# Moving the second last gated layer forward, splitting the last one into four chunks, and giving TensorE constant products in the tail

### Which function is being tuned?

```python
x = x + memory_layer(layernorm(x))     # two fast-weight memories and a neural one, scanned over the rows
x = x + gated(layernorm(x))            # the gated layer, first time
x = x + block(layernorm(x))            # block: y = y + attention(ln(y)); y = y + mlp(ln(y)), mlp with exact gelu
x = x + gated(layernorm(x))            # the gated layer, second time

def gated(x):                          # I = 352 hidden columns
    gate = fp4_linear(x, w_gate)
    y = fp4_linear(x, w_up)
    h = silu(gate) * y
    return fp4_linear(h, w_down)

def fp4_linear(x, w):                  # both operands in blocks of 16: scale = max|x| / 6, values on the grid
    xq = fp4_quant_dequant(x)          # 0, 0.5, 1, 1.5, 2, 3, 4, 6
    wq = fp4_quant_dequant(w)
    return einsum('bsk,nk->bsn', xq, wq)
```

### Which lines change?

- Layer 6 (`PENULT`) moves up: its input is quantized within step 28, gate and up run in steps 29 and 30, SiLU and `product` in step 30, `scales`, `scaled` and the first half's `to_grid` in step 31. Layer 5 (`QUICK`) turns its hidden rows one piece earlier.
- In the tail, layer 6's `turn_hidden` and `down` stand between the pieces of the last MLP and no longer behind it. VectorE does all of half 0 (sum with the MLP, statistics, quantized input) before it turns to half 1. The two residual sums move from VectorE to GpSimd.
- Layer 7's hidden rows go through `product`, `scales`, `scaled`, `to_grid` and `rescaled` in four chunks of 128 rows, where they went in two of 256.
- ScalarE runs a one-column Gelu in step 31 and a one-column SiLU behind the last Gelu (`table_of`).
- TensorE multiplies the identity with a weight into unused PSUM 14 times (`filler`), once in step 31 and 13 times in the tail, 512 or 256 columns each.

```diff
-FRONT = {1: -3, 2: 3, 3: 9, 4: 15, 5: 21, 6: 28}
-BACK = {1: 3, 2: 9, 3: 15, 4: 21, 5: 28, 6: 34}
+FRONT = {1: -3, 2: 3, 3: 9, 4: 15, 5: 21}
+BACK = {1: 3, 2: 9, 3: 15, 4: 21, 5: 28}
+PFRONT = 28
 NFFN = 2 * B
+PENULT = NFFN - 2
+QUICK = NFFN - 3
+def back_pieces(p, spots):
+    for f in BACK:
+        for spot in spots:
+            k = 4 * (p - BACK[f]) + spot - (0 if f == QUICK else 1)
+            if 0 <= k <= NT:
+                yield f, k
...
+        def quarter(x, f, g):
+            return x[:, g, :] if f == LAST_F else half(x, g)
...
             def last_add_mlp(h):
                 v.wait_ge(e["m2_psum"], LAST + h + 1)
+                v.wait_ge(e["xb_ready"], h + 1)
...
             def early(p):
+                if p == BACK[QUICK] + 1:
+                    down_sum(QUICK)
+                if p == PFRONT:
+                    ffn_norm(PENULT)
+                if p == PFRONT + 3:
+                    scales(PENULT, 0)
+                    scales(PENULT, 1)
...
+                if p == PFRONT:
+                    ffn_scaled_down(PENULT)
+                    ffn_exponents(PENULT)
+                    ffn_rounded(PENULT)
+                if p == PFRONT + 3:
+                    to_grid(PENULT, 0)
...
-            scales(6, 0)
             for h in range(HALVES):
                 last_attended(h)
-            scales(6, 1)
             for h in range(HALVES):
                 last_mlp_input(h)
-            for h in range(HALVES):
-                last_residuals(h)
-            to_grid(6, 0)
-            to_grid(6, 1)
+            to_grid(PENULT, 1)
             for h in range(HALVES):
                 last_add_mlp(h)
-            for h in range(HALVES):
                 last_ffn_input(h)
-            down_sum(6)
-            scales(7, 0)
-            scales(7, 1)
-            to_grid(7, 0)
-            to_grid(7, 1)
+            down_sum(PENULT)
+            scales(LAST_F, 0)
+            scales(LAST_F, 1)
+            for c in range(2, NT):
+                to_grid(LAST_F, c - 2)
+                scales(LAST_F, c)
+            to_grid(LAST_F, 2)
+            to_grid(LAST_F, 3)
...
+            def last_residuals(h):
+                xb = XB[:, LAST % 2, h * HC:(h + 1) * HC]
+                g.wait_ge(e["gy_ready"], LAST + h + 1)
+                step(g.tensor_tensor(xb, xb, spread(w["mb2"], 1, HC), ALU.add))
+                g.tensor_tensor(half_of(X, LAST, h), xb, half_of(X, LAST, h), ALU.add).then_inc(e["xb_ready"], 1)
...
-            scaled(6, 0)
+            rescaled(PENULT, 0)
             for h in range(HALVES):
                 norm_of("mlp", LAST + h, HC)
-            scaled(6, 1)
-            rescaled(6, 0)
-            rescaled(6, 1)
+            for h in range(HALVES):
+                last_residuals(h)
+            rescaled(PENULT, 1)
             for h in range(HALVES):
                 norm_of("ffn", LAST_F + h, HC)
...
+            product(LAST_F, 0)
+            product(LAST_F, 1)
+            scaled(LAST_F, 0)
+            for c in range(2, NT):
+                product(LAST_F, c)
+                scaled(LAST_F, c - 1)
+                rescaled(LAST_F, c - 2)
+            scaled(LAST_F, 3)
+            rescaled(LAST_F, 2)
+            rescaled(LAST_F, 3)
...
+            def table_of(func):
+                a.activation(tset[:], ident[:, 0:1], func)
...
+            def filler(bk, n):
+                t.matmul(bk[:, 0:n], ident, w["wv"][:, 0:n], start=True, stop=True)
...
+            filler(bank(7), S)
             turn_attention(NS - 1)
+            filler(bank(7), HS)
             out_project(NS - 1)
+            filler(bank(7), S)
+            filler(bank(7), HS)
+            turn_hidden(PENULT, 0)
+            down(PENULT, 0)
+            turn_hidden(PENULT, 1)
+            filler(bank(4), HS)
             last_mlp_yT(0)
-            for j in range(NJ):
+            last_mlp_hidden(0, 0)
+            down(PENULT, 1)
+            for j in range(1, NJ):
                 last_mlp_hidden(0, j)
             last_mlp_yT(1)
             last_mlp_out(0)
             for j in range(NJ):
                 last_mlp_hidden(1, j)
+            turn_hidden(PENULT, 2)
             last_mlp_out(1)
-            for c in range(NT):
-                turn_hidden(6, c)
-                down(6, c)
+            down(PENULT, 2)
+            turn_hidden(PENULT, 3)
+            down(PENULT, 3)
             for h in range(HALVES):
                 last_ffn_yT(h)
                 for c in range(h * HC, (h + 1) * HC):
-                    gate_up_of(7, c)
+                    gate_up_of(LAST_F, c)
+                if h == 0:
+                    t.wait_ge(e["x3_ready"], LAST + HALVES)
+                    for n in range(3):
+                        filler(bank(1), S)
+            for n in range(2):
+                filler(bank(1)[:, HS:S], HS)
             for c in range(NT):
-                turn_hidden(7, c)
+                turn_hidden(LAST_F, c)
+                if c < 2:
+                    for n in range(2 - c):
+                        filler(bank(1)[:, HS:S], HS)
                 if c:
-                    down(7, c - 1)
-            down(7, NT - 1)
+                    down(LAST_F, c - 1)
+            down(LAST_F, NT - 1)
```

More of the change, by code:

```diff
@@ L192, in build_program, with hscale @@
         qs = {n: sb(f"qs_{n}", [P, 64]) for n in ("max", "sc", "rc")}
+        tset = sb("tset", [P, 1])
         def half(x, g):
             return x[:, 2 * g:2 * g + 2, :].rearrange("p a k -> p (a k)")
+        def quarter(x, f, g):
+            return x[:, g, :] if f == LAST_F else half(x, g)
+        def hscale(n, f, g):
+            return hs[n][:, g // 2, (g % 2) * NF // NBLK:(g % 2 + 1) * NF // NBLK] if f == LAST_F else hs[n][:, g]
         flat_fm, flat_fb, flat_sg, flat_su = (x[:].rearrange("p a k -> p (a k)") for x in (fm, fb, sg, su))
@@ L240, in build_program @@
             q_psum k_psum v_psum qmin_ready kmin_ready qexp_ready kexp_ready q_ready k_ready v_ready kn_psum kn_ready
-            sc_psum sc_ready kv_psum kvm_ready kv_ready o_psum at_ready atT_psum atT_ready wo_done att_ready
+            sc_psum sc_ready kv_psum kvm_ready kv_ready o_psum xb_ready at_ready atT_psum atT_ready wo_done att_ready
             gy_ready gyT_psum gyT_ready m1_psum g_ready m2_psum x3_ready""".split()
@@ L628, in scales @@
                     v.wait_ge(e["hq_ready"], n - 1)
-                step(v.tensor_reduce(hs["max"][:, g], in_blocks(half(su, g)), AX, ALU.max, apply_absolute_value=True))
-                step(v.tensor_scalar(hs["sc"][:, g], hs["max"][:, g], 1.0 / 6.0, 1e-12, ALU.mult, ALU.max))
-                v.reciprocal(hs["rc"][:, g], hs["sc"][:, g]).then_inc(e["rc_ready"], 1)
+                mx, sc = hscale("max", f, g), hscale("sc", f, g)
+                step(v.tensor_reduce(mx, in_blocks(quarter(su, f, g)), AX, ALU.max, apply_absolute_value=True))
+                step(v.tensor_scalar(sc, mx, 1.0 / 6.0, 1e-12, ALU.mult, ALU.max))
+                v.reciprocal(hscale("rc", f, g), sc).then_inc(e["rc_ready"], 1)
             def to_grid(f, g):
@@ L635, in to_grid @@
                 v.wait_ge(e["hn_ready"], n + 1)
-                a, m, b_ = half(sg, g), half(fm, g), half(fb, g)
+                a, m, b_ = quarter(sg, f, g), quarter(fm, f, g), quarter(fb, f, g)
                 rounded(step, v, a, m, b_)
@@ L873, in early @@
             def early(p):
-                for f in range(1, NFFN - 1):
+                if p == BACK[QUICK] + 1:
[5 more added lines that the diff above has]
+                    scales(PENULT, 1)
+                for f in BACK:
                     if p == FRONT[f] and p >= 0:
@@ L910, in late @@
                         to_grid(f, 1)
-                    if p == BACK[f] + 1:
+                    if p == BACK[f] + 1 and f != QUICK:
                         down_sum(f)
@@ L1012, in product @@
             def product(f, k):
-                if f in DIRECT:
+                if f == LAST_F:
+                    g.wait_ge(e["gu_ready"], f * NT + k + 1)
+                elif f in DIRECT:
                     g.wait_ge(e["gu_ready"], f * NT + 2 * k + 2)
@@ L1016, in product @@
                     g.wait_ge(e["silu_ready"], f + 1 - len([d for d in DIRECT if d < f]))
-                g.tensor_tensor(half(su, k), half(sg, k), half(su, k), ALU.mult).then_inc(e["h_ready"], 1)
+                g.tensor_tensor(quarter(su, f, k), quarter(sg, f, k), quarter(su, f, k), ALU.mult).then_inc(e["h_ready"], 1)
             def scaled(f, k):
@@ L1022, in scaled @@
                 g.wait_ge(e["h_ready"], n + 1)
-                g.tensor_tensor(in_blocks(half(sg, k)), in_blocks(half(su, k)), spread(hs["rc"][:, k], 2, NBLK), ALU.mult)\
+                g.tensor_tensor(in_blocks(quarter(sg, f, k)), in_blocks(quarter(su, f, k)), spread(hscale("rc", f, k), 2, NBLK), ALU.mult)\
                     .then_inc(e["hn_ready"], 1)
@@ L1028, in rescaled @@
                 g.wait_ge(e["hn_ready"], f * NG + k + 1)
```

(92 more changed lines are left out.)

### Where does the old version spend its time?

How to read it: one execution, slowest core, us unless ns; L and a number is a source line. 1 busy time by engine, 2 the same in 40 slices (tenths; PEclk the granted TensorE clock), 3 DMA queues, 4 the chain that set the end, 5 groups by cost and what they waited for, 6 DMA issues and landing times.

```text
span 721.7 us, 12124 instructions
## 1 busy us (share of the span) xinstructions
PE 617.3 (86%) x4239; PEld 502.9 (70%) x4239; DVE 521.8 (72%) x1371; ACT 297.3 (41%) x615; POOL 233.9 (32%) x288
## 2 busy tenths in 40 slices
PE   3999798797797856999999899999999979998554
PEld 2678677566675744688787777887787767986434
DVE  6687866756949891787859939976599387664965
ACT  1434324313243214424464357445743555454341
POOL 1376601644555114422134004301331042112332
PEclk9999899758999788999999999999999999999796
DMA  5400000000000000000000000000000000000000
GB/s 161 173 1 2 1 1 0 1 0 1 1 1 1 1 0 1 1 1 2 1 1 1 2 1 1 1 1 2 0 2 15 2 1 1 1 16 1 1 15 15
DMA packets 7409, 7.81 MB, mean 11 GB/s; under 512 B 1206, under 2 KB 6838, under 8 KB 7222
## 3 DMA queue, kind: packets, MB, share of 16 engines
q1 hardware_dynamic: 7350, 7.04, 3.1%
HBM read 5.47 MB, written 1.57 MB: 10 GB/s over the span
## 4 chain that ended last, share of the span: by engine, by line
PE 56%; DVE 30%; issue 7%; ACT 4%; POOL 2%; DMA 0%; POOLq 0%; DVEq 0%; SPq 0%; ACTq 0%
PE PS L1559 5%; PE PS L1507 4%; PE PS L1670 4%; PE PS L1642 3%; PE PS L1612 3%; PE PS L1586 3%; PE PS L1613 2%; PE PS L1619 2%; PE PS L1651 2%; PE PS L1668 2%; DVE LBD L479 2%; PE PS L1681 2%; DVE bst L402 2%; PE PS L1798 2%; PE PS L1490 2%
## 5 line engine op out<-in xcount | busy, mean ns | idle before, releaser
L1034 POOL TENSOR_TENSOR LBD<-LBD 128x130 f32<-128x130 f32 x32 | 16.7, 521 | 201.2 <-DVE LBD L680 201.2
L1670 PE MATMUL PS<-kT,R 128*128 128x65 f32 x512 | 72.1, 263 | 2.0 <-POOL LBD L1036 1.6
L1670 PEld LDWEIGHTS PS<-kT,R 128*128 128x128 f32 x512 | 67.9, 191 | 7.5 <-issue 6.2
L673 DVE TENSOR_TENSOR R<-PS,w_a 128x512 f32<-128x512 f32 x64 | 41.1, 684 | 42.9 <-PE PS L1642 42.9
L652 DVE SCALAR_TENSOR_TENSOR LAT<-PS,LXc 128x512 f32<-128x512 f32 x64 | 41.2, 685 | 38.7 <-ACT LXc L1222 38.6
L1215 ACT ACTIVATE LXc<-PS 128x512 f32<-128x512 f32 x64 | 38.2, 597 | 53.2 <-PE PS L1612 44.3
L1507 PE MATMUL PS<-LXc,LTb 128*128 128x128 f32 (+1 forms) x384 | 53.1, 280 | 0.0
L1507 PEld LDWEIGHTS PS<-LXc,LTb 128*128 128x128 f32 x384 | 49.3, 198 | 1.8 <-POOL LXc L971 0.5
L1154 ACT COPY LTb<-PS 128x256 f32<-128x256 f32 x80 | 28.8, 374 | 52.8 <-PE PS L1490 52.7
L976 POOL TENSOR_TENSOR LXc<-LBD 128x128 f32<-128x128 f32 x80 | 37.6, 476 | 34.3 <-DVE LBD L479 32.0
L1559 PE MATMUL PS<-w_gu,YTf 128*128 128x352 f32 x128 | 44.7, 475 | 4.4 <-ACT su L1189 3.0
(11 more groups left out here) (273 smaller groups left out, 1533.8 us busy)
## 6 DMA issues: line engine op xcount, KB each, us to landing
w_b<-pack_b SPq DMA_DIRECT2D x1, 3011.0 KB, 10.4
X<-x SPq DMA_DIRECT2D x4, 256.0 KB, 7.3
y<-X SPq DMA_DIRECT2D x3, 256.0 KB, 2.3
w_a<-pack_a SPq DMA_DIRECT2D x1, 322.5 KB, 4.8
zscr<-pows SPq DMA_DIRECT2D x1, 256.0 KB, 2.0
zscr<-YTf SPq DMA_DIRECT2D x1, 256.0 KB, 2.7
decay_t<-zscr SPq DMA_DIRECT2D x4, 64.0 KB, 2.1
y<-X SPq DMA_DIRECT2D x2, 128.0 KB, 1.8
```

Source lines behind the costliest of these rows:

```text
L673: v.tensor_tensor(SC[:, p % 2, :, h, :], sc, spread(tri, 1, NT), ALU.mult).then_inc(e["sc_ready"], 1)
L1670: ins = t.matmul(to[:, h * DV:(h + 1) * DV], SC[:, p % 2, c, h, :], VV[:, p % 2, c, h, :], start=(c == 0), stop=True, skip_group_check=True)
```

### How fast was the old version?

| what | value |
|---|---|
| time, median of 3 (lowest, highest) | 722.61 us (722.46, 725.31) |
| the profiled execution: time, span of its profile | 723.53 us, 721.7 us |
| busy share of TensorE, VectorE, ScalarE, GpSimd | 86%, 72%, 41%, 32% |
| mean granted TensorE clock | 0.929 |

### Did it help?

The kernel now needs 0.9% less time.

The changed kernel takes 717.38 us (716.22 to 717.81) against 723.68 us for the kernel before, a ratio of 0.991 with a 95% interval of 0.9894 to 0.9925. That is 6.3 us, or 0.9%, faster: the direction that was forecast, but 9 us short of the forecast 15.5 us, with a time above the upper end of 714 us. The profiled execution took 717.81 us with a span of 716.0 us.

A forecast was written before the change was run, and what follows sets the result against it. The prediction took the last 64 us as one chain from engine to engine, with no engine full and a lowered clock. Savings of 3 + 2 + 2 + 6 + 2.5, about 15.5 us, gave 707 us, range 701 to 714.

The forecast's parts named there:

- The loop was to pay something: Loop: VectorE quantizes layer 6 in one step, GpSimd and VectorE disturb each other; nothing taken, range widened upward.
- The wait ahead of the last MLP was to shrink by 3 us: TensorE's 7.60 us wait for normalised input: 3 us shorter with both of layer 6's `scales` passes inside the loop.
- The early table load and the constants: Last MLP: early Gelu table and fillers give back 2 us of a 1.28 us load and 3.38 us of slow matmuls.
- Half 0 was to start early: Last MLP product to last gate and up copy, 15.5 us: quantizing half 0 before half 1's product ends saves about 2 us.
- Layer 7's hidden rows were to go from 12.9 to 7 us: Last gate and up copy to the second half's turn: half 0 early and chunks of half the size save 6 us.
- The last projection: Tail's end, 713.74 to 719.05: covers one chunk where it covered two, 2.5 us saved.
- The other side: Layer 6 stalls TensorE in steps 28 to 31, small pieces cost as much as large: 724 us; chance 0.02 for slower.

### Why the forecast had the direction right and the size wrong

The main cause of the measured 6.3 us is an interplay in the tail, not the move of the second last gated layer that heads the change. That move alone took 723.99 us against 723.48 us, a ratio of 1.0001: the wait ahead of the last MLP was 2.73 us shorter, but the loop 1.59 us and the MLP 1.22 us longer. The gain needs three things besides: that VectorE quantizes the first half of the last rows while the MLP's second half is still being computed (with the old order put back in the changed kernel, 721.51 us, ratio 0.9969), that TensorE keeps its clock, above all through the last MLP (without the constant products 720.25 us, ratio 0.9954, and an MLP of 12.72 us in place of 10.56), and, less clearly, that layer 7's hidden rows go in four chunks (with two halves 720.04 us, ratio 0.9946, but 1.55 us of that loss lie ahead of the chunks, in a fall of the clock whose cause is open), against 717.38 us and 0.991 for all together. The losses of about 4, 2.9 and 2.7 us add up to more than 6.3 us; they overlap, since in each of these runs part of the loss is a lower clock in some gate and up product, so the gain can't be split into shares. That the move itself is needed is not shown: no run has the rest of the change without it. The forecast went step by step:

- **The loop was to pay something, and nothing was taken for it.** Too low by 1.80 us: from VectorE's first mask product of step 28 to the end of the last output projection it took 44.41 us before and 46.21 after, and 46.00 with the move alone. In step 29 TensorE waits 0.87 us for the quantized input, which VectorE now makes within step 28, and in step 31 the two `scales` passes keep VectorE until 664.10, so that the attention's division starts only then.

- **The wait ahead of the last MLP was to shrink by 3 us.** Right in size, 7.60 to 4.39 us, but only about half of it by the way that was named. Of layer 6's two `scales` passes just the second lay wholly in that wait, and it took 1.57 us (the first began at 664.91, before the loop's end at 666.23); another 1.03 us went because VectorE's normalising operation, beside GpSimd's work before, took 1.63 us there and 0.60 after. And the loop's 1.80 us come off the gain, so the MLP starts only 1.41 us earlier.

- **The early table load and the constants were to give the MLP 2 us.** Half of it: 11.52 to 10.56 us. The constants were worth 2.16 us there (12.72 us without them, and the eight hidden products went from 3.38 to 0.70 + 1.46 us), but 1.20 us of that only made up for what the new tail's MLP takes longer than the old one; a piece of layer 6's projection now stands between the products, and ScalarE waits 0.63 us between the first two Gelus where it waited 0.38. The early load added nothing where TensorE was slow: without constants the MLP took 12.72 us with it and, with the move alone, 12.74 us without it. The 1.28 us load had run beside the slow products. What it is worth beside the constants is not shown.

- **Half 0 was to start early and save 2 us more.** The mechanism was right and the size near: from the last MLP product to the last copy of gate and up 15.52 to 14.16 us. This order, undone alone, makes that stretch 4.62 us longer (18.78 us), half of it by the clock, and the one behind it 0.91 us shorter.

- **Layer 7's hidden rows were to go from 12.9 to 7 us.** This is the step that failed, and it held most of the miss. From the last copy of gate and up to the turn of the last piece (the second half before, the last chunk after) it took 12.87 us before and 12.87 us after. I had taken the first two chunks as finished by the time the last copy ends. They were not, because VectorE was still quantizing the second half until 693.17 and then had layer 6's sum to do: it began the first chunk's scales at 693.68, although its product had been ready since 690.13. So the last copy, on which the forecast counted, was no longer what the end waited for. Behind it, at 697.60, VectorE still had the rest of one rounding, two `scales` passes and three more roundings to do, and was busy for 8.14 of the 10 us from 700. Three things kept it there. First, its sequence of work is nearly full. Second, a wait copied from the kernel with two halves made the third and fourth chunk's scales wait for GpSimd to finish the first and second, 0.97 us each; with that wait loosened and nothing else changed, the kernel took 714.43 us (ratio 0.986), and in its trace this stretch took 11.68 us. Third, GpSimd's work beside VectorE's stretches it: two operations of 1.08 and 1.01 us took 0.42 and 0.29 us once GpSimd's products were held back. That alone didn't shorten the kernel (717.50 us), so the stretching is shown and its price in time is not. The trace of the changed kernel has the late start, and one rounding operation without and with GpSimd beside it:

```profile
693.68 0.51 DVE L652 TENSOR_REDUCE hs_max<-su 128x22 f32<-128x352 f32 x1
...
696.18 0.34 DVE L380 TENSOR_SCALAR fm<-fm 128x352 f32<-128x352 f32 x1
...
701.03 0.79 POOL L1054 TENSOR_TENSOR sg<-su,hs_rc 128x352 f32<-128x352 f32 x1 [0.44 <-DVE hs_rc L654]
701.18 0.83 DVE L380 TENSOR_SCALAR fm<-fm 128x352 f32<-128x352 f32 x1
```

Nothing was taken for this disturbance in small pieces either. It was no new cost, but it did not shrink with the pieces: from such pairs (in the kernel before, 1.58 and 1.59 us beside GpSimd and 0.53 us alone) I estimate about 2.4 us of stretching in layer 7's hidden rows before, and about 2.9 us after.

The Trainium skill's page "SBUF — State Buffer" (section "Who interferes with whom") says that an instruction of VectorE with two inputs in SBUF contends with an instruction of GpSimd that reads SBUF, that one in a two-port mode, which a tensor_scalar can enter, contends with GpSimd too, and that whoever issues first holds the shared ports for the whole instruction. The trace agrees in the main: the 1.08 us operation has two SBUF inputs and ended 0.28 us after the product beside it, and the 1.01 us one is a tensor_scalar and ended 0.15 us after the next product; a block to the very end would have left 0.42 and 0.29 us, and the spans of GpSimd are rough. In which mode the tensor_scalar ran, no trace shows.

- **The last projection was to cover one chunk where it covered two: 2.5 us.** The size was right: from the start of that turn to the last sum 5.73 us (713.74 to 719.47) became 3.32 us (710.47 to 713.79). The chunks and the clock both count in it: at the full clock the same stretch took 3.50 us with two halves (713.53 to 717.03) and 2.57 us with four chunks (708.75 to 711.32, with the wait loosened); in the changed kernel the last products ran at the lower clock again.

- **The other side** was that the loop's stalls and the small pieces eat everything (724 us). Both were there, as 1.80 us in the loop and as hidden rows no shorter than before, but the other stretches still left 6.3 us. The move alone did come out at 723.99 us, with large pieces: it lost its gain to the loop and to an MLP at the lower clock.

Left open: why the clock fell in the second half's gate and up with layer 7's hidden rows in two halves, although TensorE had done the same products and waited 1.27 us in place of 1.19; what the residual sums on GpSimd are worth by themselves; and what the order, the constants and the chunks would bring without the move.

### What carries over to other kernels?

Work that is taken out of the way of one engine shows the next one: before counting a chain as shorter, add up what the engine behind it must still do in that stretch, here VectorE's roundings. Where a buffer is cut into more pieces, look again at each wait that was counted in the old pieces; one such wait was worth 2.9 us by the medians and 1.9 us by the traces here, 1.2 us of that in the stretch that it held up. And where TensorE waits between short bursts, products of constants in the wait can pay for themselves, if the waits are measured first: here 0.2 us spent in the loop bought 2.9 us over all. They pay where TensorE is on the path: 2.16 us in the MLP, but with gate and up 2.43 us shorter, ahead of a busy VectorE, the last sum came only 0.8 us earlier, counted from the MLP's end.

### What did the runs show of the hardware?

- The granted clock decided more than expected. The eight products of gate and up for one half took 2.63 us at the 2.4 GHz level and 5.06 us where TensorE had waited 2.81 or 3.76 us ahead of them without work; with constants in the wait, down to 1.19 us of idle time, they stayed at 2.63 us. The idle time does not decide it alone: with 1.27 us of it, in the run with two halves, they took 4.09 us. The Trainium skill's page "TensorE: Matmul & The Clock Gate" (section "Part 1: The HAM clock gate") says that the gate has only the two levels, full and half. The trace agrees: the three transposes of one chunk of hidden rows took 0.49 to 0.55 us or 0.85 to 0.90 us, and a stretch's mean of 0.62 is a mixture.
- Constants did not hold the clock to the end: from 700 to 710 it was granted at 0.62 in spite of three constant products there; behind the first two of them TensorE still waited 2.89 us for the second chunk.
